# A Mamba mixer in eight chunks: TensorE's products dealt out anew, the sigmoid block one state later, and an own order for the first chunk

**Profiler page.** One profiled execution on the slowest core, in us unless ns is written; L12 is line 12 of the kernel. 1 busy time (PEld: TensorE's weight loads), 2 busy tenths in 40 slices (PEclk: granted clock), 3 DMA queues, 4 the chain that ended last, 5 costly groups with the idle time before them and its releaser, 6 DMA issues. The chain is left out here.

```text
span 1342.4 us, 16302 instructions
## 1 busy us (share of the span) xinstructions
PE 1050.2 (78%) x5447; PEld 705.5 (53%) x5449; DVE 1098.5 (82%) x1438; ACT 794.6 (59%) x1420; POOL 1043.8 (78%) x555
## 2 busy tenths in 40 slices
PE   4858877887998799699869868886756524899996
PEld 2325445544654564465446445544644413688885
DVE  1029899799989988998998899789999188799995
ACT  2255675576568657756855775675564210588884
POOL 0069899989989997998899899879996010578884
PEclk9889988998999899899999999997866756899998
DMA  3021122122222212222221221121121060477762
GB/s 115 2 71 57 50 67 73 59 66 79 75 75 81 66 58 77 78 72 68 67 90 59 65 80 59 49 91 64 59 75 49 32 251 0 151 233 243 248 180 32
DMA packets 72902, 116.34 MB, mean 87 GB/s; under 512 B 11722, under 2 KB 50292, under 8 KB 68596
## 3 DMA queue, kind: packets, MB, share of 16 engines
q1 hardware_dynamic: 65396, 106.38, 23.8%
q0 software_dynamic: 7168, 8.66, 3.4%
q10 hardware_dynamic: 256, 0.26, 0.1%
HBM read 101.64 MB, written 13.37 MB: 86 GB/s over the span
## 5 line engine op out<-in xcount | busy, mean ns | idle before, releaser
L894 DVE TENSOR_TENSOR_SCAN h<-dx,carry,h 128x512 f32<-128x512 f32 x512 | 633.7, 1269 | 120.1 <-POOL h L457 78.7
L457 POOL TENSOR_TENSOR h<-du,bb 128x2048 f32<-128x2048 f32 x128 | 580.7, 4537 | 1.6
L634 ACT ACTIVATE dx<-dt,a_sb 128x512 f32<-128x512 f32 x512 | 348.3, 688 | 205.2 <-DVE h L894 201.8
L729 PE MATMUL hT<-ident,h 128*128 128x128 f32 x1280 | 209.4, 301 | 145.6 <-DVE h L894 120.4
L729 PEld LDWEIGHTS hT<-ident,h 128*128 128x128 f32 x1280 | 157.8, 153 | 251.8 <-DVE h L894 177.3
L467 POOL TENSOR_TENSOR h<-h,cc 128x1024 f32<-128x1024 f32 (+1 forms) x128 | 233.1, 1821 | 37.5 <-ACT carry L628 36.9
L866 DVE SCALAR_TENSOR_TENSOR y<-hT,c_tok,y 128x512 f32<-128x512 f32 x296 | 215.0, 728 | 25.9 <-PE hT L729 25.8
L828 PE MATMUL mm<-conv,tap_diag 128*128 128x512 f32 x256 | 117.0, 600 | 2.1 <-ACT u L681 1.7
L747 PE MATMUL acc<-ident,h 128*128 128x128 f32 x768 | 112.9, 287 | 6.6 <-POOL h L467 6.6
L828 PE MATMUL mm<-u,w_x_sb 128*128 128x512 f32 (+1 forms) x192 | 99.5, 669 | 17.5 <-ACT u L537 17.5
L747 PEld LDWEIGHTS acc<-ident,h 128*128 128x128 f32 x768 | 95.5, 150 | 24.6 <-issue 13.4
(11 more groups left out here) (204 smaller groups left out, 1676.2 us busy)
## 6 DMA issues: line engine op xcount, KB each, us to landing
bb<-b_scratch SPq DMA_DIRECT2D x128, 256.0 KB, 3.4
raw<-in_L_ffn_fc_weight_dram SPq DMA_DIRECT2D x32, 1024.0 KB, 7.4
cc<-b_scratch SPq DMA_DIRECT2D x128, 128.0 KB, 2.9
x_in<-in_L_attn_inputs_dram SPq DMA_DIRECT2D x8, 512.0 KB, 4.7
x_res<-in_L_attn_inputs_dram SPq DMA_DIRECT2D x8, 512.0 KB, 4.8
out_dram<-x_res SPq DMA_DIRECT2D x8, 512.0 KB, 4.0
xhat_dram<-xhat SPq DMA_DIRECT2D x8, 512.0 KB, 4.0
b_all<-in_L_ffn_fc_bias_dram SPq DMA_DIRECT2D x1, 2048.0 KB, 19.0
```

What stands on the lines that cost most here:

```text
L457: pool.tensor_tensor(h[ring(q, s)][:], du[par][:], bb[s % NBB][:].unsqueeze(1).broadcast_to([P, IB, TC]), ALU.mult).then_inc(db_ready, 1)
L634: act.activation(dx[i % 2][:], dt[par][:, i, :], ACT.Exp, scale=a_sb[:, i, s:s + 1]).then_inc(da_ready, 1)
L729: last = pe.transpose(hT[(n - 1) % 2][:, i * P:(i + 1) * P], h[ring(q, s)][:, i, t * P:(t + 1) * P], ident[:])
L894: dve.tensor_tensor_scan(h[ring(q, s)][:, i, :], dx[i % 2][:], h[ring(q, s)][:, i, :], carry[:, par, s, i:i + 1], ALU.mult, ALU.add).then_ ...
```

**Old kernel.**

| what | before |
|---|---|
| median of 3 runs | 1341.93 us |
| the profiled execution's own time | 1344.18 us |
| its span | 1342.4 us |
| mean granted clock of TensorE, share of full speed | 0.9 |
| VectorE busy | 1098.5 us, 82% |
| TensorE busy | 1050.2 us, 78% |
| GpSimd busy | 1043.8 us, 78% |
| ScalarE busy | 794.6 us, 59% |
| VectorE scans, 512 | 633.7 us, 1269 ns each |
| GpSimd dt * u * B, 128 | 580.7 us, 4537 ns each |
| GpSimd state times C, 128 | 233.1 us, 1821 ns each |
| tap matrices on VectorE, ahead of the first moments | 7.68 to 10.9 us, 3.23 us |
| first input product starts | 20.04 us |
| end of the last dt product's second evacuation | 74.65 us |
| VectorE tensor_tensor on 128x1024 float32 (in the expert part) | 1220 ns |

**Task.**

```python
def block(inputs, ...):                      # inputs: 2 x 2048 x 256, float32
    x = inputs + mixer(layernorm(inputs))
    return x + moe(layernorm(x))             # 16 experts, 256 tokens each

def mixer(v):                                # 512 inner channels, 16 states
    x, z = split(v @ W_in, 2)
    u = silu(causal_conv(x, conv_w, 4 taps) + conv_b)
    dt_in, Bm, Cm = split(u @ W_x, [256, 272])
    dt = softplus(dt_in @ W_dt + b_dt)
    A = -exp(A_log)                          # 512 x 16
    # for each state s and channel i, along the sequence:
    #   h[t] = exp(dt[t] * A[i, s]) * h[t-1] + dt[t] * Bm[t, s] * u[t]
    y = sum over s of h[:, s] * Cm[:, s] + u
    return (y * silu(z)) @ W_out
```

**Patch.** TensorE's and ScalarE's lists by state are dealt out anew: the convolution's products are emptied at the start of the next state instead of the end of their own, xi3 goes to state 1, and the out, dt and z products are placed differently. The Silu block, and with it the moments on VectorE, the dt products and what hangs on them, move from state 7 to state 8. Body q = -1 gets lists of its own: ScalarE loads the Silu table first and applies Silu as it empties the convolution's banks, TensorE takes its products in the order FIRST, the softplus comes between the dt evacuations, and VectorE, not GpSimd, forms dt and dt * u there. In body q = -2 the tap matrices come after the first moments.

```diff
         MID = [["uT0", "uT1"], [], ["yT0", "yT1"], ["cv0"],
-               ["cv1"], ["cv2"], ["cv3"], [],
-               ["dti1"], ["dt0"], ["dt2"], ["z0"],
-               ["xhT0", "xhT1"], ["z2"], ["rt1"], ["xnT0", "xnT1"]]
-        END = [["xi0"], ["xi1", "xi2"], ["yT2", "yT3"], ["out0", "xi3"],
-               ["out1"], ["out2"], ["out3"], ["dti0"],
-               ["bc"], ["ct", "dt1"], ["dt3"], ["z1"],
-               [], ["rt0"], ["z3"], []]
-        EVAC_A = [[], ["uT1", "xi0"], ["xi2"], ["yT2", "yT3"],
-                  ["out0", "xi3"], ["out1"], ["out2"], ["out3"],
-                  ["dti0"], ["bc"], ["ct", "dt1"], ["dt3"],
-                  ["z1"], ["xhT0"], ["z2", "rt0"], ["rt1", "z3"]]
-        EVAC_M = [["yT0"] if s == 2 else ["xhT1"] if s == 13 else [] for s in range(NS)]
-        EVAC_B = [["uT0"], ["xi1"], ["yT1"], ["cv0"],
-                  ["cv1"], ["cv2"], ["cv3"], [],
-                  ["dti1"], ["dt0"], ["dt2"], ["z0"],
-                  [], [], [], ["xnT0", "xnT1"]]
+               ["cv1"], ["cv2"], ["out1"], ["cv3"],
+               [], ["dti1"], ["dt0"], ["dt2"],
+               ["z0"], ["xhT0", "xhT1"], ["rt0"], ["xnT0", "xnT1"]]
+        END = [["xi0"], ["xi1", "xi2", "xi3"], ["yT2", "yT3"], [],
+               ["out0"], [], ["out2"], ["out3"],
+               ["dti0"], ["bc"], ["ct", "dt1"], ["dt3"],
+               ["z1"], ["z2"], ["z3", "rt1"], []]
+        EVAC_A = [[], ["uT1", "xi0"], ["xi2", "xi3"], ["yT2", "yT3"],
+                  ["cv0"], ["cv1", "out0"], ["cv2"], ["out2"],
+                  ["out3"], ["dti0"], ["bc"], ["ct", "dt1"],
+                  ["dt3"], ["z0", "z1"], ["z2"], ["z3", "rt1"]]
+        EVAC_B = [["uT0"], ["xi1"], ["yT0", "yT1"], [],
+                  [], [], ["out1"], ["cv3"],
+                  [], ["dti1"], ["dt0"], ["dt2"],
+                  [], ["xhT0", "xhT1"], ["rt0"], ["xnT0", "xnT1"]]
+        FIRST = ["xi0", "xi1", "cv0", "xi2", "cv1", "xi3", "cv2", "cv3", "dti0", "dti1", "bc", "dt0", "dt1", "dt2",
+                 "dt3", "ct", "z0", "z1", "z2", "z3", "xnT0", "xnT1"]
...
+        BANK_FIRST = {name: k % 2 for k, name in enumerate(FIRST)}
...
+            for name in (FIRST if q == -1 else wanted(ORDER, q)):
+                bank = (BANK_FIRST if q == -1 else BANK)[name]
+                USE[q, name] = len(USE), bank, in_bank[bank]
+                in_bank[bank] += 1
...
-                            if post and s == 9:
+                            if post and s == 10:
...
-                            if pre and s in (13, 14):
+                            if units and pre and s in (13, 14):
...
+                        if q == -1:
+                            first_chunk(q)
+                            return
...
-                            if s == 7 and (pre or units):
+                            if s == 8 and units:
 
                                 act.preload_act_table_set(SILU_SET)
                                 if pre:
-                                    evacuated(act, q, "cv0")
+                                    evacuated(act, q, "cv2")
                                     evacuated(act, q, "cv3")
                                     act.activation(u[:], u[:], ACT.Silu).then_inc(u_ready, 1)
-                                if units:
-                                    evacuated(act, q - 1, "z2")
-                                    evacuated(act, q - 1, "z3")
-                                    act.activation(zg[par][:], zg[par][:], ACT.Silu).then_inc(zg_ready, 1)
+                                evacuated(act, q - 1, "z2")
+                                evacuated(act, q - 1, "z3")
+                                act.activation(zg[par][:], zg[par][:], ACT.Silu).then_inc(zg_ready, 1)
                                 act.preload_act_table_set(LOG_SET)
-                            if post and s == 9:
-                                act.wait_ge(norm_mid, p * 7 + 1)
-                                act.activation(nt_mid[:, 1, :], nt_mid[:, 0, :], ACT.Ln).then_inc(guess_mid, 1)
-                                act.wait_ge(guess_mid, p * 2 + 1)
-                                act.activation(nt_mid[:, 2, :], nt_mid[:, 1, :], ACT.Exp, scale=-0.5
-                                               ).then_inc(guess_mid, 1)
                             if pre and s == 5:
-                                keep_tail(a, nxt)
-                            if ahead and s == 11:
-
-                                act.wait_ge(norm_in, c * 7 + 1)
-                                act.activation(nt_in[:, 1, :], nt_in[:, 0, :], ACT.Ln).then_inc(guess_in, 1)
-                                act.wait_ge(guess_in, c * 2 + 1)
-                                act.activation(nt_in[:, 2, :], nt_in[:, 1, :], ACT.Exp, scale=-0.5).then_inc(guess_in, 1)
+                                keep_tail(q, a, nxt)
+                            if post and s == 10:
+                                guess(norm_mid, p, nt_mid, guess_mid)
+                            if ahead and s == 10:
+                                guess(norm_in, c, nt_in, guess_in)
+                            if ahead and s == 14:
+                                normalise_in(c, (2, 3))
+
+                            if units:
+                                decay(q, par, s, 2)
+                            if post and s == 11:
+                                normalise_mid(q, p, (0, 1))
                             if pre and s == 12:
-                                softplus_exp(q, a, 0)
+                                softplus_log(a, 0)
                             if pre and s == 13:
                                 softplus_log(a, 1)
-
-                            if units:
-                                decay(q, par, s, 2)
-                            for name in wanted(EVAC_M[s], q):
-                                evacuate(q, name)
-                            if post and s == 10:
-                                normalise_mid(q, p, (0, 1))
-                            if post and s == 11:
-                                normalise_mid(q, p, (2, 3))
-                            if pre and s == 12:
-                                softplus_log(a, 0)
                             if units:
                                 decay(q, par, s, 3)
 
                             for name in wanted(EVAC_B[s], q):
                                 evacuate(q, name)
+                            if pre and s == 11:
+                                softplus_exp(q, a, 0)
                             if pre and s == 12:
                                 softplus_exp(q, a, 1)
+                            if post and s == 12:
+                                normalise_mid(q, p, (2, 3))
                             if ahead and s == 13:
                                 normalise_in(c, (0, 1))
-                            if ahead and s == 14:
-                                normalise_in(c, (2, 3))
                             if post and s == 15:
                                 evacuated(act, q, "rt0")
                                 evacuated(act, q, "rt1")
                                 act.dma_start(lt[row_of(p) * E:(row_of(p) + 1) * E, :], logitT[:]).then_inc(logit_stored, 16)
 
-                    def keep_tail(a, nxt):
-
-                        evacuated(act, a - 1, "xi2")
-                        evacuated(act, a - 1, "xi3")
+                    def first_chunk(q):
+
+                        act.preload_act_table_set(SILU_SET)
+                        for name in ("xi0", "xi1", "cv0", "xi2", "cv1", "xi3", "cv2"):
+                            evacuate(q, name)
+                        keep_tail(q, 0, 0)
+                        evacuate(q, "cv3")
+                        act.preload_act_table_set(LOG_SET)
+                        guess(norm_in, 1, nt_in, guess_in)
+                        for name in ("dti0", "dti1", "bc", "dt0", "dt1"):
+                            evacuate(q, name)
+                        softplus_exp(q, 0, 0)
+                        evacuate(q, "dt2")
+                        softplus_log(0, 0)
+                        evacuate(q, "dt3")
+                        softplus_exp(q, 0, 1)
+                        softplus_log(0, 1)
+                        for name in ("ct", "z0", "z1"):
+                            evacuate(q, name)
+                        normalise_in(1, range(TT))
+                        for name in ("z2", "z3", "xnT0", "xnT1"):
+                            evacuate(q, name)
+
...
+                        if kind == "cv" and q < 0:
+                            act.activation(u[:, k, :], bank[:], ACT.Silu, bias=vecs[:, CONVB + k:CONVB + k + 1]
+                                           ).then_inc(free, 1)
+                            return
...
+                        if q == -1:
+                            for name in FIRST:
+                                product(q, name)
+                            return
...
                         if name == "dti0":
```

(93 more changed lines are left out.)

**Estimate beforehand.** The prediction took nearly full GpSimd to bound the chunks, gaining only its own waits: 1342 us less 20 for the filling and 22 for the chunks gives 1300 us, range 1280 to 1318.

**Outcome.** Change in run time: -3.6%.

| | before | after |
|---|---|---|
| median | 1342.41 us (4 runs) | 1294.30 us (4 runs, 1293.71 to 1295.01) |
| ratio, 95% interval | | 0.964 (0.9624 to 0.9657) |
| span of the profiled execution | 1342.4 us | 1292.4 us |
| filling: start to GpSimd's first dt * u * B | 88.6 us | 67.1 us |
| chunks: from there to its last (128th) | 930.9 us | 901.3 us |

So of the span's 50.0 us the filling gave 21.5 and the chunks 29.6, and 1.1 us came back at the end.

What follows compares the result with a forecast made beforehand.

Steps and rivals of the forecast that it cites:

- The filling: Filling of the pipeline before the first scan, overlapped by nothing: about 20 us shorter in all.
- the tap matrices: Head of the path to the first scan: forming these matrices leaves it, 3.2 us.
- the wait for u: Before the first scan: Silu while emptying the banks removes TensorE's 4.00 us wait for u.
- gaps: Before the first scan: the new order removes some 2 us of smaller gaps.
- the clock: Before the first scan: eight or so products at half clock after TensorE's wait become shorter, about 3 us.
- the end of this path: From the last dt evacuation to the first scan: 10 us instead of 18.5.
- The step that VectorE does dt and dt * u in half GpSimd's time: Before the first scan: dt and dt * u on VectorE take about 1.2 us each, against GpSimd's 2.3.
- The step that GpSimd, as the fullest engine, can gain only what it waits itself: Chunks: GpSimd, busy 102.80 us in 110, gains only its own waits, chiefly 27.9 us for carries.
- VectorE's wait around the Silu block: Chunks: this wait and the TensorE wait after it move by a state and mostly stay.
- the cause of the late decays: Chunks: mostly ScalarE standing in convolution evacuations, 63.6 us; emptying a state later saves some 4 us a chunk.
- The forecast for the chunks: Sixteen states of each of eight chunks: about 2.7 us a chunk gained, 22 us in all.
- The strongest way to end slower: Chunks: TensorE pile-ups in states 1 and 2 and a longer Silu wait lose 48 us, about 1370; slower 0.02.

**Why the prediction was right, and where a step of it was wrong.**

The main cause of the 48 us is twofold. The filling, from the start to GpSimd's first dt * u * B, is 21.5 us shorter. And in the chunks, from there to GpSimd's last dt * u * B, GpSimd, which is busy for 873 us in either kernel, stands idle for 28 us (901.3 - 873.2) instead of 57 (930.9 - 873.9). Before, TensorE needed 7.34 us for each of states 4 to 6, which held a convolution and an output product, where GpSimd needs 6.8. So in each of the chunks 1 to 6 VectorE came 4.4 us behind GpSimd to the state with the Silu block (ScalarE's Silu and its two table loads, with the moments on VectorE), and GpSimd, having used up its lead, waited 3.4 us behind it for a carry, the last value of a scan that ScalarE copies out.

- The time, 1300 us with a range of 1280 to 1318, held: 1294.3 us.
- The filling, predicted at 20 us, gave 21.5. Part by part: up to the first input product 2.5 us (20.04 to 17.56; 3.2 predicted for the tap matrices); from there to the first W_x product 6.5 us (31.1 to 24.6; 4 for the wait for u and 2 for gaps predicted); from there to the first dt product 2.8 us (13.4 to 10.6; 3 predicted for the clock: after 4.00 us in which TensorE waited for u the granted clock of this part was 0.79, a mean of its two levels, 0.52 up to 57 us, near 1.2 GHz, and 1.00 behind; with no such wait it is 1.00 throughout, at 2.4 GHz, and the 24 products with W_x take 10.66 instead of 13.47 us); from there to GpSimd's first dt * u * B 9.8 us (24.1 to 14.3). For the end of this path the prediction counted 10 us, instead of 18.5, from the last dt evacuation to the first scan; it came to 10.5 (62.20 to 72.73 us). With the first chunk's order alone the kernel took 1317.9 us, 24.6 less than before, 3.1 of it in the part behind the chunks, and its chunks stayed at 929.7 us. At the first scan 1.1 us of the 21.5 is lost again: the scan now waits for ScalarE, which has z and the next chunk's input to finish first.
- The step that VectorE does dt and dt * u in half GpSimd's time was taken from an operation in the expert part (1220 ns) and came out at 1.22 us. The Trainium skill ("GPSIMD Engine Reference", Performance versus the Vector engine) states 4497 ns for GpSimd and 2293 ns for VectorE on a tensor_tensor of 2048 float32 elements; this trace agrees, with 4537 ns for dt * u * B on GpSimd at that size and 2.34 against 1.22 us at half of it.
- The step that GpSimd, as the fullest engine, can gain only what it waits itself held in kind: its named waits fell by 27.3 us, the chunks by 29.6. The size, 22 us, was 7.6 too small. The prediction let VectorE's wait around the Silu block "mostly stay", but in state 8, where three transposed tiles of state 7 are still to be added, it is gone (1.78 us before that state's third scan block, none after), and 22.8 of the 27.3 us are GpSimd's wait for carries, most of which stood behind this block. With GpSimd's product with C left out for two of the four channel blocks, 100 us less work, the two orders lie 57.9 us apart instead of 48.1, so its load took about 10 us of the gain.
- The step that failed is the cause of the late decays. The prediction put VectorE's 40 us of waits for decays down to ScalarE standing in the convolution's evacuations, and the gain to emptying them a state later. With the three evacuations that had moved put back into their own state, the changed kernel took 1293.2 us, no slower. ScalarE stood there for TensorE, and TensorE was late because states 3 to 6 held more products than fit beside its transposes and sums. With half of the output products' blocks left out of the old kernel, which relieves just these states, it took 1318.9 us, 24.3 less; its chunks took 908.4 us instead of 930.9, and GpSimd's wait for carries fell from 27.9 to 6.0 us. The forecast for the chunks came out near in spite of this step, because it was bounded by GpSimd's own waits; in that it was lucky.
- Nor is the crowding by itself the cost. With it put back into the changed kernel, TensorE again needed 7.34 us in such states and VectorE waited 32 us for decays (6.8 of them at the first scan), yet the kernel took 1298.3 us, 4 more. Nearly all of the 4 lie in one chunk, 118.8 us long, in which TensorE's granted clock was 0.62 for 8 us; chunks 1 to 4 took 115.8 to 115.9 us each, 115.6 to 115.7 with the change and 119.9 before. VectorE then came to the Silu block only 1.9 us behind GpSimd. What cost time was the sum of delays beyond GpSimd's lead: without the crowding the old order wins 22.5 of the chunks' 29.6 us, and with it the new order keeps 25.4.
- The strongest way to end slower, three input products in state 1 and four transposes in state 2, showed no cost: VectorE's wait for transposed states fell from 25.8 to 21.5 us.

What stays open: in the run with the crowding put back, the chunks still differed from the kernel before in several things (xi3 in state 1, a state without products ahead of the Silu block, the block beside three tiles, and the order of ScalarE's smaller work behind it). How the gain that remained there divides among them was not tried, nor was a later emptying of the convolution in the old lists. And it is not known why the part after the chunks took between 316 and 326 us from one kernel to the next, with code that is the same there.

**What to carry to other kernels.**

Where several engines run in step with a lead of one or two steps, add up each engine's work per step, not per chunk: TensorE was 78% busy overall and yet the slowest in four of sixteen steps. A wait on an engine that is not the limit cost little here (0.2 to 0.7 us a chunk) until it had eaten the limiting engine's lead, so read the lead (when the one ends a step and the other begins it) ahead of the heaviest step, and account for a gain by the waits of the engine that is nearly full. And an engine that stands waiting in an evacuation may only pass on the lateness of the one that fills the bank: put the evacuation elsewhere by itself before calling it the cause.

**What the runs showed of the hardware.**

GpSimd's small operations became slower while VectorE formed the tap matrices beside them, which they now overlap: between 10.5 and 12.6 us five operations on 128x4 elements took 0.30 to 0.48 us each, against 0.19 to 0.23 us for the same operations later, and 0.20 to 0.23 us in the kernel before.

```profile
9.38 3.19 DVE L944 TENSOR_SCALAR tap_diag<-ident,vecs 128x128 f32<-128x128 f32 x16
...
10.52 0.35 POOL L476 TENSOR_TENSOR nt_in<-nt_in 128x4 f32<-128x4 f32 x1 [0.65 <-ACT nt_in L611]
...
12.13 0.48 POOL L484 TENSOR_SCALAR nt_in<-nt_in 128x4 f32<-128x4 f32 x1
...
43.94 0.20 POOL L476 TENSOR_TENSOR nt_in<-nt_in 128x4 f32<-128x4 f32 x1 [20.53 <-ACT nt_in L611]
...
45.07 0.23 POOL L484 TENSOR_SCALAR nt_in<-nt_in 128x4 f32<-128x4 f32 x1
```

That is most of the 0.7 us by which the head of the filling, up to the first input product, gained less than the 3.2 us of the tap matrices that left it. The Trainium skill ("SBUF — State Buffer", Who interferes with whom) says that some operations of VectorE, tensor_scalar in its two-port modes among them, and GpSimd's take a shared pair of ports by an exclusive lock. The operations here are 0.1 to 0.25 us longer, about one VectorE operation of 0.2 us or less, but no run here tells a lock from another cause.
